# Segment groups moved behind the message stage, three of them fetched row by row

### Which function is being tuned?

```python
xn = layernorm(x)                               # 12500 x 256
# gnn: mean of the neighbours' rows, 200000 edges, dst sorted
summed = segment_sum(xn[src], dst, 12500)
counts = segment_sum(ones(200000), dst, 12500)
agg = summed / maximum(counts, 1)
gnn = relu(agg @ W_l.T + b_l + xn @ W_r.T) + xn
# mix: linear attention over all 12500 rows, Q = elu(xn Wq)+1, K = elu(xn Wk)+1
msg = Q @ (K.T @ V) / (Q @ K.sum(0))            # per head of 32
msg = layernorm(msg @ Wm)*g1 + b1
msg = layernorm(relu(concat(xn, msg) @ W1) @ W2)*g2 + b2
x = x + gnn + (xn + msg)
x = x + ffn_of_the_top_half(layernorm(x))
```

### What was edited?

The steps of the message stage have six and five groups in turn (270 in all), and 24 groups lie in the tail. A pair of steps has eleven groups, each with a fixed slot. The last five groups of a pair use a slot for the second time and count on semaphores of their own. Three tail groups (the fourth to sixth) are not gathered by GpSimd: SP reads their indices into registers and issues one DMA of one row per edge, 32 in each step of the message stage, into a buffer `rowt` of its own, which begins in the part of `srcI` that has been used. For this SP's message stage is written out in place of a loop. The DMA scratch of GpSimd's queue is halved to make room. VectorE's last sum is added with one addition in place of two rounds. Semaphores are merged.

```diff
-KG, MG = 2, 6
-NG = NSUP * (KG + MG)
+KG = 2
+MPAIR = (6, 5)
+NG = NSUP * 8
 RING = 6
-TAIL = 7
-MFULL = NSUP - TAIL
+MAT = KG * NSUP
+TAILAT = MAT + sum(MPAIR[i % 2] for i in range(NSUP))
+TAIL = NG - TAILAT
+ROWG = range(TAILAT + 3, TAILAT + 6)
+ROWT = len(ROWG) * TPG
+ROWB = 16
+ROWFREE = 8
+RW = 2 * D + 2
...
-        srcI = sb("srcI", [P, NG, TPG], i32)
+        src_raw = sb("src_raw", [P, ROWFREE * RW // 2 + NG * TPG], i32)
+        srcI = src_raw[:, ROWFREE * RW // 2:].rearrange("p (g t) -> p g t", t=TPG)
+        rowt = src_raw[:, 0:ROWT * RW // 2].bitcast(f16).rearrange("p (t c) -> p t c", c=RW)
...
+        def m_first(s, j):
+            return MAT + sum(MPAIR) * j + sum(MPAIR[:s])
+        def position(g):
+            return (g - MAT) % sum(MPAIR) if MAT <= g < TAILAT else (g - TAILAT) % RING if g >= TAILAT else (g - MAT) % RING
+        def slot_of(g):
+            return (position(g) + MAT) % RING
+        def landing(g):
+            p = position(g)
+            return rows_m[p - RING] if p >= RING else rows_in[slot_of(g)]
...
+            def row_part(tile, half, part):
+                _, v = nc.values_load_multi_w_load_instructions(
+                    row_i[:, part * ROWB:(part + 1) * ROWB], engines=[mybir.EngineType.SP], ...)
+                for k in range(ROWB):
+                    p = half * 4 * ROWB + part * ROWB + k
+                    e.dma_start(rowt[p:p + 1, tile, 0:2 * D], xtab[ds(v[k], 1), :]).then_inc(by_row, 16)
+            def m_io(i, s, j, tile=None, half=0):
+                if tile is not None and s == 0:
+                    row_list(tile, half)
...
                     m_load(i + 1, 1 - s)
+                if tile is not None:
+                    if s == 0:
+                        e.wait_ge(row_idx, 16 * j + 16)
+                        alone(e, stood)
+                    row_part(tile, half, 2 * s)
...
                     m_load_xT(i + 1, 1 - s)
+                if tile is not None:
+                    row_part(tile, half, 2 * s + 1)
                 if past(i, 2):
                     l_store(i - 2, s)
-            steps(e, m_io, NSUP, 2)
+            e.wait_ge(grp_used, 2 * ROWB)
+            for s in range(2):
+                m_io(s, s, 0, 0, 0)
+            for j in range(1, NSUP // 2):
...
+                for s in range(2):
+                    m_io(2 * j + s, s, j, j // 2, j % 2)
+            m_io(NSUP - 1, (NSUP - 1) % 2, NSUP // 2)
...
             for g in range(NG):
-                s = g % RING
-                if g >= RING:
-                    e.wait_ge(grp_used, g - RING + 1)
+                if not fetched(g):
+                    continue
+                s = slot_of(g)
+                if s in last_of:
+                    e.wait_ge(grp_used, last_of[s] + 1)
                     alone(e, stood)
+                last_of[s] = g
...
-            for k, g in enumerate(tail):
-                seg(*place(g), *seg_values(e, mybir.EngineType.PE, g, 1)[0])
+            for k in range(RING):
+                span = seg_values(e, mybir.EngineType.PE, TAILAT + k, 1)[0]
+                if fetched(TAILAT + k):
+                    seg(landing(TAILAT + k), landed(TAILAT + k), slot_of(TAILAT + k), *span)
+                else:
+                    seg(by_row, ROWT * P + 1, TAILAT + k - ROWG[0], *span, held=rowt)
...
+            with e.Fori(1, TAIL // RING - 1) as j:
+                spans = seg_values(e, mybir.EngineType.PE, TAILAT + RING * j, RING)
+                for k in range(RING):
+                    seg(landing(TAILAT + k), landed(TAILAT + k) + TPG * j, slot_of(TAILAT + k), *spans[k])
...
-    nc = bacc.Bacc("TRN2", target_bir_lowering=False, num_devices=1)
+    nc = bacc.Bacc("TRN2", target_bir_lowering=False, num_devices=1, dynamic_dma_scratch_size=8192)
```

More of the change, by code:

```diff
@@ L61 @@
 assert NBLK % 2 == 0 and NSEL % 2 == 1 and NBLK % BPB == 0 and NBLK % PCH == 0 and NG * GE >= E and NG <= CH * P
-assert NSUP % GCH == 0 and 0 < LASTC < P and KG * 3 == RING and MG == RING and MFULL % 2 == 0
+assert NSUP % GCH == 0 and 0 < LASTC < P and KG * 3 == RING and ROWT * P == (NSUP - 1) * 2 * ROWB and (ROWG[-1] + 1) * GE <= E and TAIL % RING == 0 and TAIL // RING > 2
 def past(i, k):
@@ L247, in build @@
         edges_in = sem("edges_in")
-        edges_pad = sem("edges_pad")
-        edges_cast = sem("edges_cast")
+        edges_set = sem("edges_set")
         tr_ps = sem("tr_ps")
@@ L254, in build @@
         bnd_whole = sem("bnd_whole")
-        bnd_out = sem("bnd_out")
-        bnd_in = sem("bnd_in")
+        bnd_moved = sem("bnd_moved")
         bnd_ready = sem("bnd_ready")
@@ L276, in build @@
         rows_in = [sem(f"rows_in{i}") for i in range(RING)]
-        ones_set = sem("ones_set")
+        rows_m = [sem(f"rows_m{i}") for i in range(sum(MPAIR) - RING)]
+        row_idx = sem("row_idx")
+        by_row = sem("by_row")
         iota_ps = sem("iota_ps")
@@ L281, in build @@
         bnd_tab = sem("bnd_tab")
-        k_x_in = [sem(f"k_x_in{i}") for i in range(3)]
+        x_rows_in = [sem(f"x_rows_in{i}") for i in range(3)]
         k_xn = sem("k_xn")
@@ L299, in build @@
         kvbd_set = sem("kvbd_set")
-        m_x_in = [sem(f"m_x_in{i}") for i in range(2)]
         m_xT_in = [sem(f"m_xT_in{i}") for i in range(2)]
@@ L344, in build @@
         s_tab_set = sem("s_tab_set")
-        s_in_col = sem("s_in_col")
+        s_placed = sem("s_placed")
         s_lane = sem("s_lane")
-        s_a = sem("s_a")
         s_mm = sem("s_mm")
@@ L409, in build @@
         gjunk = part(gkeep, 1536, (2, D))
+        row_i = bnd[0:1, :, :].rearrange("o g k -> o (g k)")[:, 0:4 * ROWB]
         lin_h = [part(flat(wkv_s[:, :, :]), 512 * s, (2, D)).bitcast(f32r) for s in range(2)]
@@ L470, in seg_values, with fetched, landed @@
             return [tuple(v[3 * t:3 * t + 3]) for t in range(n)]
[L473 to L496, removed]
+        def m_first(s, j):
[4 more added lines that the diff above has]
+            return (position(g) + MAT) % RING
+        def fetched(g):
+            return g not in ROWG
+        def landing(g):
+            p = position(g)
+            return rows_m[p - RING] if p >= RING else rows_in[slot_of(g)]
+        def landed(g):
+            return TPG * len([o for o in range(g + 1) if landing(o) is landing(g) and fetched(o)])
         key_loads = [(wq_s[:, :, :], Wq.rearrange("(k p) n -> p k n", p=P)),
@@ L540, in _ @@
                             t[0:(CH - 1) * P * GE].rearrange("(c p e) -> p c e", p=P, e=GE)).then_inc(edges_in, 16)
-            e.wait_ge(edges_pad, 2)
+            e.wait_ge(edges_set, 2)
             o = (CH - 1) * P * GE
@@ L561, in _ @@
             e.dma_start(bounds_d.rearrange("(c p) k -> p c k", p=P),
-                        small_i[:, 0:2 * CH].rearrange("p (c k) -> p c k", k=2)).then_inc(bnd_out, 16)
+                        small_i[:, 0:2 * CH].rearrange("p (c k) -> p c k", k=2)).then_inc(bnd_moved, 16)
             e.wait_ge(tr_ps, 2 * CH + 2)
             for i in range(2):
-                e.dma_start(kx[i], rows(x, 2 * i)).then_inc(k_x_in[i], 16)
-            e.wait_ge(bnd_out, 16)
-            e.dma_start(raw_i, bounds_d[0:NG, :].rearrange("(o g) k -> o (g k)", o=1)).then_inc(bnd_in, 16)
+                e.dma_start(kx[i], rows(x, 2 * i)).then_inc(x_rows_in[i], 16)
+            e.wait_ge(bnd_moved, 16)
+            e.dma_start(raw_i, bounds_d[0:NG, :].rearrange("(o g) k -> o (g k)", o=1)).then_inc(bnd_moved, 16)
             with nc.allow_non_contiguous_dma("a few hundred biases"):
@@ L577, in k_io @@
                         e.wait_ge(k_xn, i)
-                    e.dma_start(kx[(s + 2) % 3], rows(x, 2 * i + 4)).then_inc(k_x_in[(s + 2) % 3], 16)
+                    e.dma_start(kx[(s + 2) % 3], rows(x, 2 * i + 4)).then_inc(x_rows_in[(s + 2) % 3], 16)
                 e.wait_ge(k_xnT, i + 1)
@@ L590, in m_load @@
             def m_load(i, s):
-                e.dma_start(mx[s], rows(x, 2 * i)).then_inc(m_x_in[s], 16)
+                e.dma_start(mx[s], rows(x, 2 * i)).then_inc(x_rows_in[s], 16)
                 e.dma_start(flat(mq[s]), turned(q_d, i)).then_inc(m_q_in[s], 16)
@@ L603, in l_store, with row_list @@
                 e.dma_start(to[:, 2 * D:4 * D], flat(lin_l[s])).then_inc(l_out[s], 16)
-            def m_io(i, s, j):
+            def row_list(tile, half):
+                o = ROWG[0] * GE + tile * P + half * 4 * ROWB
+                e.dma_start(row_i, src[o:o + 4 * ROWB].rearrange("(o e) -> o e", o=1)).then_inc(row_idx, 16)
+            def row_part(tile, half, part):
+                _, v = nc.values_load_multi_w_load_instructions(
+                    row_i[:, part * ROWB:(part + 1) * ROWB], engines=[mybir.EngineType.SP], min_val=0, max_val=NPAD - 1,
+                    skip_runtime_bounds_check_because="node numbers below the count of nodes")
+                for k in range(ROWB):
[4 more added lines that the diff above has]
+                    row_list(tile, half)
```

(132 more changed lines are left out.)

### Where does the old version spend its time?

The page is one execution under the profiler, slowest core; times in us unless marked ns, Lnnn a source line. Parts: engine busy times, 40 slices in busy tenths (PEclk is TensorE's granted clock), DMA queues, the critical chain, the costliest instruction groups (busy, mean ns, idle before and its releaser), DMA issues.

```text
span 3045.4 us, 48865 instructions
## 1 busy us (share of the span) xinstructions
PE 2361.4 (78%) x13352; PEld 1919.8 (63%) x13353; DVE 1321.1 (43%) x3156; ACT 902.9 (30%) x1949; POOL 1696.4 (56%) x1817
## 2 busy tenths in 40 slices
PE   0478888785877777786778787778888798959999
PEld 0366666664655655565656665656666677839998
DVE  8433333333333423333333344344444448964444
ACT  8323222221221211221212122112222225835544
POOL 3566666655665656665656666666666641114553
PEclk6699898997888888988888889898889898959999
DMA  9654455444443444444444444444444447951111
GB/s 317 192 149 148 147 152 150 148 146 126 123 135 117 133 122 128 132 129 124 126 122 128 129 138 127 128 131 133 132 127 131 134 126 224 297 190 40 45 44 36
DMA packets 218373, 419.29 MB, mean 138 GB/s; under 512 B 40580, under 2 KB 107142, under 8 KB 218287
## 3 DMA queue, kind: packets, MB, share of 16 engines
q0 software_dynamic: 88352, 243.57, 28.1%
q1 hardware_dynamic: 129118, 173.95, 16.9%
q10 hardware_dynamic: 816, 0.79, 0.1%
HBM read 321.63 MB, written 96.52 MB: 137 GB/s over the span
## 4 chain that ended last, share of the span: by engine, by line
PE 44%; another core or an unknown queue 17%; issue 17%; DVE 10%; DVEq 6%; ACT 3%; DMA 1%; ACTq 0%; POOL 0%; POOLq 0%; SPq 0%
PE ps L1779 9%; PE ps L1626 8%; PE ps L1547 4%; PE ps L1549 4%; PE ps L1636 3%; DVEq L467 3%; PE ps L1674 3%; PE ps L1719 3%; PE ps L1592 2%; PE ps L1532 2%; DVE onehot L889 2%; PE ps L1644 2%; DVEq L889 1%; PE ps L1656 1%
## 5 line engine op out<-in xcount | busy, mean ns | idle before, releaser
L712 POOL DMA_INDIRECT gath_raw<-xtab,srcI x1563 | 1485.4, 950 | 918.8 <-issue 438.2
L1547 PE MATMUL ps<-gath_raw,onehot 128*128 128x256 f16 x1956 | 496.8, 289 | 181.4 <-issue 111.3
L889 DVE SCALAR_TENSOR_TENSOR onehot<-ps,blkbase,dstF 128x512 f32 x489 | 355.4, 746 | 361.7 <-issue 274.6
L1549 PE MATMUL ps<-gath_raw,onehot 128*128 128x257 f16 x1956 | 498.5, 289 | 17.0 <-issue 16.8
L1626 PE MATMUL ps<-work,w_s 128*128 128x256 f32 x1568 | 435.4, 433 | 57.0 <-issue 55.5
L1626 PEld LDWEIGHTS ps<-work,w_s 128*128 128x128 f32 x1568 | 333.6, 219 | 121.2 <-issue 67.7
L1547 PEld LDWEIGHTS ps<-gath_raw,onehot 128*128 x1956 | 199.3, 102 | 268.0 <-issue 235.4
L1779 PE MATMUL ps<-split_raw 128*128 128x256 f32 x2376 | 294.5, 285 | 1.8 <-DVE split_raw L1226 1.5
L963 DVE BATCH_NORM_STATS2 stats<-ps 128x6 f32<-128x256 f32 x196 | 74.4, 422 | 501.3 <-issue 171.3
L1779 PEld LDWEIGHTS ps<-split_raw 128*128 128x128 f32 x2376 | 289.2, 193 | 2.9 <-issue 1.9
L1592 PE MATMUL ps<-wkv_s,work 128*128 128x256 f32 x784 | 220.2, 443 | 63.7 <-ACT work L1349 61.8
(11 more groups left out here) (215 smaller groups left out, 3002.4 us busy)
## 6 DMA issues: line engine op xcount, KB each, us to landing
work<-x_in SPq DMA_DIRECT2D x98, 256.0 KB
lin_raw<-lin_d POOLq DMA_DIRECT2D x49, 512.0 KB, 4.4
gath_raw<-xtab,srcI POOLq DMA_INDIRECT x1563
agg<-x_in SPq DMA_DIRECT2D x14, 896.0 KB, 7.3
xt_d<-work SPq DMA_DIRECT2D x49, 256.0 KB
q_d<-work SPq DMA_DIRECT2D x49, 256.0 KB
work<-q_d SPq DMA_DIRECT2D x49, 256.0 KB
work<-xt_d SPq DMA_DIRECT2D x49, 256.0 KB
```

The costliest lines, as they stand in the source:

```text
L712: e.indirect_dma_start(out=gath[:, TPG * s + t, 0:2 * D], out_offset=None, in_=xtab[:, :], in_offset=bass.IndirectOffsetOnAxis(ap=srcI[:, ...
L889: v.scalar_tensor_tensor(out=onehots[:, ds(p % OHN * TPG, TPG), :], in0=ps[:, columns:columns + 1, 0:P].to_broadcast(shape), scalar=blkbas ...
L1547: t.matmul(ps[:, ds(BG + k % 2, 1), 0:D], oh, gath[:, r, 0:D], start=False, stop=False, skip_group_check=True)
L1549: last = t.matmul(ps[:, ds(BG + k % 2, 1), 0:AGW], oh, gath[:, r, D:2 * D + 1], start=False, stop=q == TPG - 1, skip_group_check=True)
```

### How fast was the old version?

| | |
|---|---|
| time, median of 3 runs | 3046.39 us (3043.65 to 3051.48) |
| profiled execution | 3047.11 us, span 3045.4 us |
| PE busy | 2361.4 us (78%) |
| DVE / ACT / POOL busy | 43% / 30% / 56% |
| L712 POOL, gathers, x1563 | 1485.4 us busy, mean 950 ns |
| L1547 + L1549 PE, segment products | 496.8 + 498.5 us busy |
| L889 DVE, one-hots, x489 | 355.4 us busy |
| window 700 to 1200 us | PE 368.31 us busy, granted clock 0.85, POOL gathers 306.10 us |
| window 1700 to 2200 us | PE 399.14 us busy, granted clock 0.88, POOL gathers 313.52 us |
| window 2433 to 2497 us | PE 56.26 us of 64 busy, granted clock 0.92 |
| longest chain, share of the span | PE 44%, issue 17%, unknown queue 17%, DVE 10% |

### Did it help?

Run time went up by 1.6%.

| | before | after |
|---|---|---|
| time, median | 3048.94 us (3043.05 to 3057.69, 8 runs) | 3098.23 us (3090.05 to 3103.38, 7 runs) |
| ratio | | 1.0157, 95% interval 1.0136 to 1.0177 |
| profiled execution | 3047.11 us | 3096.64 us, span 3094.8 us |

The kernel became 49 us slower; the forecast was no change.

A forecast was written before the change was run, and what follows sets the result against it. TensorE was taken to bound the message steps and GpSimd's gathers the tail after the change; 49 to 70 us off, 59 us on, 2 us for SP's delays and 1 us back gave 3047 us, range 3018 to 3075.

The forecast's parts named there:

- SP's row copies: Message stage: 32 per step at about 0.5 us issue each fit into SP's waits, delaying some loads and stores; 2 us added.
- strongest way to the other side: Smaller scratch or SP's late stores delay every step by half a microsecond or more; about 3075 us; chance of slower 0.32.
- the three groups that were fetched so: Tail: the three groups that SP fetches keep it from being 15 us longer.
- the two large terms: Message steps lose 49 to 70 us, tail gains 59 us; they cancel, between 11 us faster and 10 us slower.
- A group out of a step: Message stage: each group removed saves 2.9 us, or 4.1 us by the whole-stage average; seventeen groups leave.
- The tail from its first to its last used group: Behind the last step: 67 lists at 1.25 us, plus 2 and 4 us, make 90 us, 59 us more than before.
- The saved last addition: VectorE's last sum: one addition saved gives back about 1 us.
- The smaller DMA scratch: GpSimd's gather queue: taken to be free, since few lists are in flight at once.

### Why was the prediction wrong, and where it was right?

The main cause is SP's row copies. The prediction took 32 of them per step at about 0.5 us each, said that they fit into SP's waits and delay some loads and stores, and charged 2 us for them. That is the step that failed: they cost 52 to 61 us. With one bulk copy in place of the 1536 small ones and of the loads of their indices, and nothing else changed, the kernel took 3037.15 us in place of 3098.23. By the profiles it was 52 us less, of which 50 had been won by the start of the last step (the mean step took 34.31 us in place of 35.33).

Two things were wrong in that step. The first is the spacing. It was taken from two or three large stores, and half of the copies do follow the one before within 0.48 us, but the mean is 0.86 us. They fill 27 us of each 35 us step, and SP's waits fell from 1128 to 64 us of a window of 1590 us. The store of `r_d` that SP issues between them came 15 us later in the step and the load of x 11 us later (medians), and ScalarE waited 49 us for that store. The second is that fitting into the waits was taken for being nearly free. With half of the copies left out, but all index loads kept, the copies took 16 us of each step, which is what the prediction had counted with. SP again waited 444 us of 1590, and still nearly half of the loss stayed (ratio to the kernel before 1.0048, against 0.9959 with the bulk copy and 1.0157 with all copies). The store of `r_d` still came 7 us late there. By which way this half acts, lateness, the index loads or disturbance of other engines, isn't settled.

The prediction named SP's late stores, or the smaller scratch, as its strongest way to the other side, at half a microsecond a step and 3075 us; the copies cost 1.0 us a step. What they bought was little: the three groups that were fetched so had been said to keep the tail from being 15 us longer, and when GpSimd gathered them instead it was only 7 us longer.

That the two large terms cancel came out, but both were too small by about as much, which is luck: the steps were to give back 49 to 70 us and gave 90, and the tail was to grow by 59 us and, with the bulk copy, grew by 89 us from its first to its last used group. With no row copies at all and every group moved as in the change, the ratio to the kernel before was 0.9987 (0.9969 to 1.0005).

- A group out of a step was put at 2.9 to 4.1 us from late steps of six and five groups. With the bulk copy in place of the row copies the 47 steps from step 1 to step 48 took 90.5 us less with 18 groups fewer, 5.0 us each. The four late steps of each kind did not stand for the stage: in the kernel before, a group took 1.19 passes in the first sixteen steps and 1.42 in the last ten with six groups, and yet the steps took 36.0 and 36.7 us. Why a group is worth 5.0 us stays open. (The clock in the last steps, which the prediction gave as 0.93, is 0.92 in the trace.)
- The tail from its first to its last used group was put at 90 us: 84 us for 67 lists at 1.25 us, 2 us for late slots and 4 us behind the last list. It took 119.3 us in the kernel after. GpSimd's last list went out 103.3 us after the first used group, as it also waited, once 10.4 us for the slot of the seventh group. That group's rows had been asked for 38 us before it was used: TensorE was late, not the rows. And 16 us, not 4, lie behind the last list, because TensorE was then six groups behind.
- The saved last addition was put at 1 us. From the last used group to the inverted counts it took 4.8 us before and 2.4 us after.

What the tail's sum lacked is that neither the gathers nor the other engines set it alone. Without the gathers of its last 18 groups it took 81.4 us, against 119.1 with them, so TensorE and VectorE alone need nearly what the gathers need (84 us), and with both at work it takes longer than either. Two things differ beside the waits. Among 530 register and branch instructions of the two engines 30 took some 0.7 us with gathers running, and none did without; TensorE's granted clock was 0.70 there and 0.85 without, which made it busy 10 us longer. How much each adds to the tail is not shown. Writing the tail out in place of loops took 3.6 us off the tail only. Here a sum that took the larger of two rates that are nearly equal came out too low.

The smaller DMA scratch was taken to be free. Alone it gave a ratio of 1.0027 (1.0004 to 1.0049), so it may cost some microseconds; it explains no large part of the 49 us.

The engines' register loads are a cost of the tail too. The rows are those of the two engines' loads in the window from 2480 to 2580 us of the kernel after, one of 3 values and three of 18 on each (ns min/median/max):

```profile
L476 PEldq TENSOR_LOAD <-bnd x4: 766/1898/4255, 2480.4 to 2557.0; - x4
L476 DVEq TENSOR_LOAD <-bnd x4: 757/2336/4062, 2480.4 to 2546.9; - x4
```

A load of 3 values takes 0.77 us, 0.26 us per value. The three of 18 on TensorE take 4.26, 1.61 and 2.19 us, 0.09 to 0.24 us per value. The Trainium skill, in "Runtime: NRT & Kernel Launch", section "Instruction fetch mechanics", puts such a load at about 200 ns per register even in bulk. This trace comes near it for the loads of 3 and the longest of 18; the shorter two stay below it, and the measurement decides. Loading six groups' values at once took 1.6 to 4.3 us here, against 4.6 us for six loads of 0.77.

### What carries over to other kernels?

A queue that mostly waits was no free place for many small copies, even where they fitted into its waits: count them, take the spacing from copies of the same kind, and check what the queue's other loads and stores are needed for and when. Before work is moved behind a stage, compare what it costs inside, read over the whole stage, with what it costs outside for every engine that takes part. Where two of them need nearly the same time there, as here, allow for a time longer than the larger one.

### What was not expected of the hardware?

Beside running gathers, plain register and branch instructions of TensorE's, VectorE's and SP's sequencers, mostly under 0.1 us (medians 0.03 to 0.05 us in the stage), now and then take 0.7 us, several in a row; between 1585 and 1595 us of the kernel before they fall by turns on these engines, mostly one each 0.7 us. In the tail there were 34 of them on two engines (23.4 us) in the kernel after and none without gathers; SP had some 380 between 750 and 2350 us (about 263 us) once it issued row copies, each with an address from a register, against 46 in the kernel before. What is shared there, no run here shows.

GpSimd's gathers pause 2 to 4 us every 8 or 12 lists though the slot has often been free for 5 us or more, before as after: all pauses together are 445.8 us before, at most some 30 us of them waits for a slot, and the simple sum of lists at 1.25 us knows nothing of them.
